# Attention output by PV in two groups of eight heads, with the key tails as tiles of half the rows

## The chip, the cores and the metric

The kernel runs on one core of one Trainium2 chip. The metric is the device time of one launch in microseconds (us). The time before is 628.72 us, the median of three runs (628.15 to 629.51).

## The reference, cut to what matters

32 images become 36 tokens each (a linear layer on patches); 128 text tokens are appended, so that a batch element is a sequence of T = 164 tokens of width 256. Then come a causal attention layer over the whole width and the layer that this change touches:

```
q, k, v = split(layernorm(h) @ W_qkv)            # 16 heads of 16 columns
sim = mean_h(cos(g_h, q_h)); pos = rescaled(sim) > 0.9
x_pos = softmax(q k^T over the 5 registers and pos keys) v
x_neg = softmax(q k^T over the 5 registers and the other keys) v
out[:5]  = (x_pos[:5] + x_neg[:5]) / 2           # the registers: both answers
out[5:]  = x_pos or x_neg, by the class of the query
h + out @ W_proj + b_proj
```

Each query needs the answer of its own class alone, and only the five registers need both. So the kernel computes TQ = T + 5 = 169 query columns per batch element.

## The kernel before, in words

A first phase embeds the tokens, runs the causal attention and leaves q, k (in HBM) and v (in SBUF) for all batch elements. The second phase, `second_phase`, goes through the 32 batch elements with five engines side by side. Each engine's program is written out by hand as a list of stages, and `run_steps` plays the list once per step. A stage with lag 3 works on batch element n = step - 3. Steps 8 to 31 are a loop unrolled by four. Nothing but these lists and the semaphores sets the order.

The 164 keys of a batch element do not fit 128 partitions. The first 128 keys are the main part; the last 36 are the tail. For the tail, two heads (u = 0 and u = 1) share one buffer: head 0's 36 keys lie in rows 0 to 35 and head 1's in rows 64 to 99 (GAP = 64). There are 8 sets of two heads each.

PE's stages in one step, in order (`between` and `BURSTS`, end of the PE program):

- a burst of logits for sets 0 and 1 (`both_sets`, L1160): for each set 12 matmuls. Six (`pA`) give the row maxima of element n = step, six (`pB`) the shifted logits of element step - 2. They are tiles of half the rows: set i's `pB` uses rows from 64*(i%2), and `pA` uses the other half. Set i waits until DVE has reduced `pA` of two sets before (`a_max`), and until ACT has taken `pB` of two sets before (`e_set`).
- in every second step the projection of the odd element's main rows (`project(2)`, L1261), then PV of eight heads (`pv_group`, L1204; turns 2 and 3), then `max_rows` (L1215).
- the burst of sets 2 and 3, then `c1_first` and `c1_tail` (L1224, L1231): transposes of the attention outputs back to query rows, four for the first 128 queries and four for the last 41.
- the burst of sets 4 and 5, then PV of four heads (turn 0), then `c2` (L1240): four transposes of the normed outputs.
- the burst of sets 6 and 7, then `project(0)` (tails of both elements of a pair, in the one kind of step) and PV of four heads (turn 1), and `project(1)` (main rows of the even element, in the other kind of step).

PV of a head is two float32 matmuls that accumulate in `pO`: the values (`vm`, 32 columns: 16 value columns, a column of ones for the softmax denominator, the rest unused) are the weights, `em` = exp(logits) streams 169 columns. Four heads lie side by side in the array's columns (`32*q`). In the trace, a float32 matmul of PV or of the projections has two records.

The other engines: ACT makes `em` (`e_set`, L1318), copies `pO` to `os` (`os_copy`, L1306) and the c2 result to `of` (`of_copy`, L1312). DVE makes the maxima (`a_max`, L1378), the reciprocals of the denominators (`denominators`, L1387), the norms (`norm`, L1396) and the residual sums (L1411, L1414). POOL adds the register columns (`registers`, L1030), which `project(0)` and `project(1)` wait for, and lays out `vm`. SP issues the loads and stores.

Of the kernel before, what the change touches and what calls it, by code (L numbers as in the profile page):

```python
# [87 lines left out]
def fusion_program(nc, xt, txt, w_tok, b_tok, a_wqt, a_wkt, a_wv, f_wqkv, f_wqt, f_g, f_wp, f_bp, consts, consts16, out):  # L88
# [9 lines left out]
    with ExitStack() as whole:  # L98
# [21 lines left out]
        early = sb("early", [P, 4 * GH * (TQ + T)], F16)  # L120
        ident = con[:, C_ID:C_ID + P]
        keep = (con, ident16, ident, h0, ht, wv2, wp, bp, vall, parts_of_sim, spread, regs, cls, ones2, blank, early)
# [54 lines left out]
def first_phase(nc, block, sem, keep, scratch, xt, txt, w_tok, b_tok, a_wqt, a_wkt, a_wv, f_wqkv, f_wqt, f_g, f_wp, f_bp, consts, consts16):  # L177

    con, ident16, ident, h0, ht, wv2, wp, bp, vall, parts_of_sim, spread, regs, cls, ones2, blank, early = keep
    with ExitStack() as ctx:  # L180
# [78 lines left out]
        st_reg = sem("st_reg")  # L259
# [23 lines left out]
        def _(sp):  # L283
# [32 lines left out]
            def load_h(n, k, half):  # L316
# [44 lines left out]
            def keep_rows(n, k, half):  # L361
                sp.wait_ge(s["x2t_lo"], 2 * n + 2)
                dst = rows_of_pair(vall, n)
                if isinstance(n, int) and n == VORDER[0]:
# [5 lines left out]
                           (0, 1, late_weights), (1, 1, first_queries), (LASTV - 2, 1, load_stack(0)), (LASTV - 1, 1, load_stack(1)), (LASTV - 1, 1, load_stack(2)),  # L370
# [240 lines left out]
        def _(act):  # L611
# [11 lines left out]
            def split_w2(n, k, half):  # L623
                act.wait_ge(ld_w3, 48)
# [262 lines left out]
    return s, ended, ld_stack, st_reg, st_x, v_out, va_ready, nrm_ready, class_step  # L887


def second_phase(nc, block, first, keep, scratch, out):  # L890

    con, ident16, ident, h0, ht, wv2, wp, bp, vall, parts_of_sim, spread, regs, cls, ones2, blank, early = keep
    s1, ended, ld_stack, st_reg, st_x, v_out, va_ready, nrm_ready, class_step = first
    with ExitStack() as ctx:
# [17 lines left out]
        os_ = sb("os", [P, 4, TQ])  # L912
        rd = sb("rd", [P, 2, H])
        on = sb("on", [P, 2, D])
        OFW = KC * TQ + 24
# [54 lines left out]
        def _(pool):  # L970
            first_ended(pool)
            blanks = [(of[j][:, KC * TQ:OFW], 0.0) for j in range(2)]
            blanks += [(on[:, 1, :], 0.0)]
# [51 lines left out]
            def registers(n, k, half):  # L1025

                pool.wait_ge(s["of_copied"], n + 1)
                pool.sem_inc(s["pool_turn"], 1)
                o3 = of[k % 2][:, 0:KC * TQ].rearrange("p (c t) -> p c t", c=KC)
                pool.tensor_tensor(o3[:, :, 0:REG], o3[:, :, 0:REG], o3[:, :, T:TQ], ALU.add).then_inc(s["of_ready"], 1)  # L1030
# [66 lines left out]
        def _(pe):  # L1097
# [35 lines left out]
            pe.wait_ge(s["set_up"], POOL_SETUP)  # L1133
            pe.wait_ge(s["dve_set_up"], DVE_SETUP)
# [56 lines left out]
            def pv_group(a, turn):  # L1191
                def emit(n, k, half):
                    if turn == 0:
                        pe.wait_ge(s["vm_ready"], 3 * n + 3)
                        pe.sem_inc(s["pe_turn"], 1)
                    if turn % 2 == 0:
                        need(pe, s["os_ready"], 2 * n - 1 + turn // 2)
                    pe.wait_ge(s["e_ready"], NG * n + 4 * (turn // 2) + 3 + turn % 2)
                    for part in range(2):
                        for q in range(4):  # L1200
                            h = 4 * a + q
                            g, u = (h % GH) // 2, h % 2
                            e0 = (2 if part else u) * TQ
                            mm = pe.matmul(pO[32 * q:32 * q + 32, turn // 2, (turn % 2) * TQ:(turn % 2 + 1) * TQ],  # L1204
                                           vm[k][:, part * VP + 17 * h:part * VP + 17 * h + 32], em[:, 2 * g + h // GH, e0:e0 + TQ],
                                           start=(part == 0), stop=(part == 1), skip_group_check=True)
                    mm.then_inc(s["pv_done"], 1)
                return emit

# [7 lines left out]
            def c1_first(n, k, half):  # L1217
# [5 lines left out]
                for a in range(4):  # L1223
                    mm = pe.transpose(pX[:, 0, a * P:(a + 1) * P], os_[:, a, 0:P], ident)  # L1224
# [25 lines left out]
            def project(part):  # L1250
                def emit(n, k, half):
# [5 lines left out]
                    for b in range(2) if part == 0 else (part - 1,):  # L1257
                        w, t, at = (GAP if b == 0 else TAIL, P, GAP * b) if part == 0 else (P, 0, 0)
                        dst = pX[at:at + w, 1, 0:D] if part == 0 else pX[:, 0, b * D:(b + 1) * D]
                        for c in range(KC):  # L1260
                            mm = pe.matmul(dst, of[b][:, c * TQ + t:c * TQ + t + w], wp[:, c, :], start=(c == 0), stop=(c == KC - 1))  # L1261
# [18 lines left out]
        def _(act):  # L1280
# [199 lines left out]
```

## Time and profile before

| | |
|---|---|
| median of 3 runs | 628.72 us |
| the profiled execution's own time | 628.8 us |
| its span | 627.0 us |
| mean granted TensorE clock | 0.978 |
| PE busy (matmuls) | 572.1 us, 91% of the span |
| DVE busy | 425.1 us, 68% |
| ACT busy | 330.2 us, 53% |
| POOL busy | 140.1 us, 22% |

The span is what the profiler sees from the first to the last instruction; 1.8 us of the execution's own time lie around it. A row of the timeline gives the start, then the time from the first start to the last end of the records that it merges, then engine, line, operation, output<-input, weights rows*columns, the streamed shape, and their number. Square brackets hold idle time of the engine just ahead and what ended it. Rows of two overlapping operations run side by side. The second phase's steps run from about 318 us to the end.

### The profile page before, as it was taken

The numbers are of one execution on the slowest core, as the hardware profiler recorded it, in microseconds if no ns is written. First come the engines' busy times: TensorE is split into PE (matmuls) and PEld (weight loads), VectorE is DVE, ScalarE is ACT, GpSimd is POOL, SyncE is SP. The second block draws the span as 40 slices with busy tenths as digits, with TensorE's granted clock in tenths as the row PEclk, the third lists the DMA queues.
The fourth block names the chain that finished last, engine by engine and source line by source line (L and its number), as shares of the span: only waits on it lengthen the run. The fifth ranks groups of instructions, "written<-read, shape, count | busy, mean of one in ns | idle before, by whom it ended". The sixth has DMA issues, their size and how long they took to land.

```text
span 627.0 us, 24589 instructions
## 1 busy us (share of the span) xinstructions
PE 572.1 (91%) x8737; PEld 407.2 (65%) x8737; DVE 425.1 (68%) x1084; ACT 330.2 (53%) x795; POOL 140.1 (22%) x348
## 2 busy tenths in 40 slices
PE   4777899999999999988998999999999999999996
PEld 3655677777777777656765666666666666666663
DVE  0236778887888888765157777777777777777731
ACT  0015346566556565542337666666665666566661
POOL 4010112112111213212012232223323222332220
PEclk8978999999999999989998999999999999999998
DMA  7741145344444433584301222222222222222100
GB/s 237 226 125 30 52 98 88 89 108 102 97 106 105 87 81 73 116 143 95 50 2 42 89 86 65 77 89 84 78 74 89 73 69 74 90 83 69 50 25 22
DMA packets 66970, 53.94 MB, mean 86 GB/s; under 512 B 44296, under 2 KB 56200, under 8 KB 66920
## 3 DMA queue, kind: packets, MB, share of 16 engines
q1 hardware_dynamic: 66920, 53.27, 33.4%
q8 instruction: 32, 0.52, 0.4%
q14 instruction: 18, 0.15, 0.1%
HBM read 30.19 MB, written 18.19 MB: 77 GB/s over the span
## 4 chain that ended last, share of the span: by engine, by line
PE 72%; DVE 12%; issue 5%; ACT 5%; DMA 2%; POOL 2%; SPq 1%; DVEq 0%; ACTq 0%; POOLq 0%
PE pO L1204 14%; PE pP L473 11%; PE pX L1261 8%; PE pB L1160 6%; PE pP L443 3%; PE pV L473 3%; PE pS L473 3%; PE pO L165 3%; PE pB L165 3%; PE pX L1224 3%; PE pX L1240 3%; PE pT L480 3%; DVE mx L1378 2%; ACT os L1306 2%; PE pX L1231 2%
## 5 line engine op out<-in xcount | busy, mean ns | idle before, releaser
L1378 DVE TENSOR_REDUCE mx<-pA 128x3 f32<-128x492 f32 x256 | 159.3, 663 | 79.7 <-PE pA L1160 78.9
L1318 ACT ACTIVATE em<-pB 128x507 f32<-128x507 f32 x256 | 137.8, 589 | 38.9 <-PE pB L1160 38.7
L1204 PE MATMUL pO<-em,vm 128*32 128x169 f32 x2048 | 94.5, 313 | 1.1
L1160 PE MATMUL pB<-early 51*64 51x169 f16 (+1 forms) x1536 | 85.9, 239 | 4.7 <-DVE mx L1378 2.4
L1160 PE MATMUL pA<-early 50*64 50x164 f16 (+1 forms) x1536 | 84.0, 237 | 0.0
L1160 PEld LDWEIGHTS pB<-early 51*64 51x64 f16 (+1 forms) x1536 | 53.5, 102 | 37.9 <-issue 37.6
L1204 PEld LDWEIGHTS pO<-em,vm 128*32 128x32 f32 x2048 | 58.2, 110 | 26.6 <-issue 16.0
L473 PE MATMUL pP<-x2t,wqk 128*128 128x328 f16 x384 | 60.0, 307 | 4.3 <-DVE x2t L837 2.7
L1261 PE MATMUL pX<-wp,of 128*128 128x256 f32 (+2 forms) x256 | 55.0, 408 | 3.1 <-POOL of L1030 2.2
L1160 PEld LDWEIGHTS pA<-early 50*64 50x64 f16 (+1 forms) x1536 | 51.9, 104 | 1.7 <-issue 1.7
L473 PEld LDWEIGHTS pP<-x2t,wqk 128*128 128x128 f16 x384 | 35.7, 98 | 25.5 <-issue 5.5
L395 POOL TENSOR_SCALAR ve<-mv 128x3 f32<-128x3 f32 x32 | 6.3, 198 | 186.9 <-DVE mv L784 186.6
L1306 ACT ACTIVATE os<-pO 128x338 f32<-128x338 f32 x64 | 28.4, 444 | 26.5 <-PE pO L1204 25.9
L1261 PEld LDWEIGHTS pX<-wp,of 128*128 128x128 f32 (+2 forms) x256 | 30.4, 161 | 17.5 <-POOL of L1030 6.3
L473 PE MATMUL pV<-wvs,x1t 128*128 128x256 f16 (+2 forms) x384 | 39.7, 274 | 0.0
L681 ACT ACTIVATE qsq<-pP 128x656 f32<-128x656 f32 x16 | 11.5, 718 | 50.4 <-PE pP L473 50.4
L443 PE MATMUL pP<-wt,early 128*128 128x256 f32 x108 | 30.1, 442 | 8.2 <-DMA early<-xt 5.0
L1030 POOL TENSOR_TENSOR of<-of 128x10 f32<-128x10 f32 x32 | 6.8, 212 | 133.0 <-ACT of L1312 133.0
L473 PEld LDWEIGHTS pV<-wvs,x1t 128*128 128x128 f16 (+2 forms) x384 | 31.1, 101 | 7.0 <-issue 3.4
L789 DVE TENSOR_SCALAR x<-h,mv,rs 128x256 f32 (+1 forms) x64 | 23.9, 416 | 13.0 <-POOL rs L397 13.0
L480 PE MATMUL pT<-con,x 128*128 128x128 f32 (+1 forms) x192 | 26.5, 274 | 6.6 <-DVE x L789 6.6
L1396 DVE SCALAR_TENSOR_TENSOR on<-pX,con,rd 128x256 f32<-128x256 f32 x64 | 30.7, 480 | 2.3
(170 smaller groups left out, 989.9 us busy)
## 6 DMA issues: line engine op xcount, KB each, us to landing
q_stack<-qhl SPq DMA_DIRECT2D x64, 84.5 KB, 3.2
k_stack<-khl SPq DMA_DIRECT2D x64, 82.0 KB, 4.5
early<-k_stack SPq DMA_DIRECT2D x64, 82.0 KB
early<-q_stack SPq DMA_DIRECT2D x56, 89.8 KB
vall<-x2t SPq DMA_DIRECT2D x15, 328.0 KB, 4.6
out<-ot SPq DMA_DIRECT2D x16, 256.0 KB
early<-xt SPq DMA_DIRECT2D x9, 384.0 KB, 4.2
h<-txt SPq DMA_DIRECT2D x16, 184.0 KB
```

The source lines that it names most:

```text
L165: mm = pe.matmul(dst, x[:, i, c, b * T + t:b * T + t + w], wv2[:, j, c, :], start=(m == 0), stop=(m == len(terms) - 1), skip_group_check=True)
L443: mm = pe.matmul(pP[:, n % 2, 0:D], xi[n % 3][:, c, :], wt[:, c, :], start=(c == 0), stop=(c == KE - 1))
L473: mm = pe.matmul(dst, lhs(i, c), rhs(j, c), start=(m == 0), stop=(m == len(terms) - 1), skip_group_check=True)
L480: mm = pe.transpose(pT[:, c, j * P:j * P + w], x[0:w, j, c * P:(c + 1) * P], ident[0:w, 0:w])
L789: dve.tensor_scalar(x[0:w, j, :], rows(n, j), mv[0:w, j, 0:1], rs[0:w, j:j + 1], ALU.subtract, ALU.mult).then_inc(s[ready], 1)
L1160: mm = pe.matmul(bank[c][GAP * m:GAP * m + w, u * rw:(u + 1) * rw], left[k][at:at + rows, slot * lw + c0:slot * lw + c0 + w], right[k][at: ...
L1204: mm = pe.matmul(pO[32 * q:32 * q + 32, turn // 2, (turn % 2) * TQ:(turn % 2 + 1) * TQ], vm[k][:, part * VP + 17 * h:part * VP + 17 * h + ...
L1261: mm = pe.matmul(dst, of[b][:, c * TQ + t:c * TQ + t + w], wp[:, c, :], start=(c == 0), stop=(c == KC - 1))
L1306: nc.scalar.activation(os_[:, i::2, :], pO[:, i, 0:2 * TQ].rearrange("p (a t) -> p a t", a=2), ACT.Copy).then_inc(s["os_ready"], 1)
L1318: nc.scalar.activation(em[:, i, :], pB[i % 2][:, 0:3 * TQ], ACT.Exp).then_inc(s["e_ready"], 1)
L1378: dve.tensor_reduce(mx[k % 2][:, 3 * first:3 * first + 3], pA[first % 2][:, 0:3 * T].rearrange("p (u t) -> p u t", t=T), AX_X, ALU.max).th ...
L1396: dve.scalar_tensor_tensor(out=on[0:r, i, :].rearrange("p (h d) -> p h d", h=H), in0=t4[:, :, 0:16], scalar=con[0:r, C_HALF + i:C_HALF + i ...
```

## The change: what it does

PV goes from four groups of four heads to two groups (G = 0, 1) of eight. In a group, eight main matmuls come first, in four column tiles of all 128 rows. Then come eight tail matmuls, each on the 36 rows of its own head alone (rows from 0 or from 64) instead of on all 128 rows. Heads u = 0 and u = 1 write to different banks of `pO`. Group 0 stands where turn 0 stood; turn 1's place after the burst of sets 6 and 7 is empty; group 1 stands where turns 2 and 3 stood.

The last 41 queries of both groups are copied side by side into a new buffer `ost` (columns 0 and 64), which takes a second ACT instruction per copy. `c1_tail` then has two transposes of 105 columns instead of four of 41, the tail norms work on 105 rows of 8 heads instead of 41 rows of 16, and `c2` has three transposes instead of four. The order of heads in the output changes, so the projection weights `wp` are loaded in permuted pieces (eight DMAs) at a later step, with two small DMAs for a column of halves.

```diff
             def output_weights(n, k, half):
+                rows = f_wp.rearrange("(G s d) c x -> c s d G x", G=2, d=DH)
+                for u in range(2):
+                    for q in range(4):
+                        at = 64 * u + DH * q
+                        sp.dma_start(wp[at:at + DH, :, :], rows[q % 2, 2 * (q // 2) + u]).then_inc(ld_wp, 16)
+                for e in range(2):
+                    sp.dma_start(halves[GAP * e:GAP * e + GAP, :], consts[0:GAP, C_HALF:C_HALF + 2]).then_inc(ld_wp, 16)
...
-                           (0, 1, late_weights), (1, 1, first_queries), ...
+                           (0, 1, late_weights), (3, 1, output_weights), (1, 1, first_queries), ...
...
-            def pv_group(a, turn):
+            def pv_group(G):
                 def emit(n, k, half):
-                    if turn == 0:
+                    if G == 0:
                         pe.wait_ge(s["vm_ready"], 3 * n + 3)
-                    if turn % 2 == 0:
-                        need(pe, s["os_ready"], 2 * n - 1 + turn // 2)
-                    pe.wait_ge(s["e_ready"], NG * n + 4 * (turn // 2) + 3 + turn % 2)
-                    for part in range(2):
+                    need(pe, s["os_ready"], 2 * n + G)
+                    pe.wait_ge(s["e_ready"], NG * n + 4 * G + 4)
+                    for u in range(2):
                         for q in range(4):
-                            h = 4 * a + q
-                            mm = pe.matmul(pO[32 * q:32 * q + 32, turn // 2, (turn % 2) * TQ:(turn % 2 + 1) * TQ],
-                                           vm[k][:, part * VP + 17 * h:part * VP + 17 * h + 32], em[:, 2 * g + h // GH, e0:e0 + TQ],
+                            head(G, u, q, k, False)
+                    for q in range(4):
+                        for u in range(2):
+                            mm = head(G, u, q, k, True)
                     mm.then_inc(s["pv_done"], 1)
+            def head(G, u, q, k, tail):
+                rows, e0 = (slice(GAP * u, GAP * u + TAIL), 2 * TQ) if tail else (slice(0, P), u * TQ)
+                return pe.matmul(pO[32 * q:32 * q + 32, u, G * TQ:(G + 1) * TQ], vm[k][rows, ...], em[rows, 2 * g + c, e0:e0 + TQ], ...)
...
-                for a in range(4):
-                    mm = pe.transpose(pX[0:QTAIL, 1, a * P:(a + 1) * P], os_[:, a, P:TQ], ident)
+                for u in range(2):
+                    mm = pe.transpose(pX[0:TT, 1, u * P:(u + 1) * P], ost[:, u, 0:TT], ident)
...
-                for i, c0 in ((1, P), (0, 0)):
-                    for c in range(KC):
-                        mm = pe.transpose(pX[:, 0, c * TQ + c0:c * TQ + c0 + P], on[:, i, c * P:(c + 1) * P], ident)
+                for c in range(KC):
+                    pe.transpose(pX[:, 0, c * P:(c + 1) * P], on[:, 0, c * P:(c + 1) * P], ident)
+                mm = pe.transpose(pX[:, 0, OFT:OFT + TT], on[0:TT, 1, 0:P], ident[0:TT, 0:TT])
...
-            between = {0: [(4, B, project(2)), (3, B, pv_group(1, 2))], 1: [(3, B, pv_group(3, 3)), (1, B, max_rows)],
-                       2: [(3, B, c1_first), (3, B, c1_tail)], 4: [(2, B, pv_group(0, 0))], 5: [(3, B, c2)],
-                       6: [(3, B, project(0))], 7: [(2, B, pv_group(2, 1)), (3, B, project(1))]}
+            between = {0: [(4, B, project(2)), (3, B, pv_group(1))], 1: [(1, B, max_rows)], 2: [(3, B, c1_first), (3, B, c1_tail)],
+                       4: [(2, B, pv_group(0))], 5: [(3, B, c2)], 6: [(3, B, project(0))], 7: [(3, B, project(1))]}
...
-                    nc.scalar.activation(os_[:, i::2, :], pO[:, i, 0:2 * TQ].rearrange("p (a t) -> p a t", a=2), ACT.Copy)
+                    nc.scalar.activation(os_[:, 2 * G:2 * G + 2, :], pO[:, :, G * TQ:G * TQ + P], ACT.Copy)
+                    nc.scalar.activation(ost[:, :, GAP * G:GAP * G + QTAIL], pO[:, :, G * TQ + P:(G + 1) * TQ], ACT.Copy)
...
-            between = {1: [(1, B, mt_copy), (3, B, os_copy(1))], 5: [(3, B, of_copy)], 7: [(2, B, os_copy(0))]}
+            between = {1: [(3, B, os_copy(1)), (1, B, mt_copy)], 5: [(3, B, of_copy)], 6: [(2, B, os_copy(0))]}
...
+            SHAPES = ((P, H), (TT, GH))               # rows and heads of the main and of the tail norms
```

On PE, between the burst of sets 4 and 5 and that of sets 6 and 7, before:

```order
L1160 MATMUL pA<-early 41x164 x2
L1194 ISA
L55 ISA
L1204 MATMUL pO<-em,vm 32x169 x8
L1240 MATMUL pX<-con,on 128x128 x4
L55 REGISTER_ALU
L1160 MATMUL pB<-early 64x169 x2
```

And of the change:

```order
L1175 MATMUL pA<-early 41x164 x2
L1210 ISA
L55 REGISTER_ALU
L1227 MATMUL pO<-em,vm 32x169 x16
L1258 MATMUL pX<-con,on 128x128 x2
L1259 MATMUL pX<-con,on 128x105
L55 REGISTER_ALU
L1175 MATMUL pB<-early 64x169 x2
```

PV has 16 matmuls here instead of 8, and the transposes behind it are three instead of four.

On PE, from the end of the burst of sets 6 and 7, past the burst of sets 0 and 1, to PV, before:

```order
L1261 MATMUL pX<-wp,of 64x256 x2
L1261 MATMUL pX<-wp,of 36x256 x2
L1204 MATMUL pO<-em,vm 32x169 x8
L55 ISA
...
L1160 MATMUL pA<-early 41x164 x2
L1261 MATMUL pX<-wp,of 128x256 x2
L1198 REGISTER_ALU
L1204 MATMUL pO<-em,vm 32x169 x8
L1198 REGISTER_ALU
L1204 MATMUL pO<-em,vm 32x169 x8
```

And of the change:

```order
L1280 MATMUL pX<-wp,of 64x256 x2
L1280 MATMUL pX<-wp,of 36x256 x2
L55 ISA
...
L1175 MATMUL pA<-early 41x164 x2
L1280 MATMUL pX<-wp,of 128x256 x2
L55 REGISTER_ALU
L1212 REGISTER_ALU
L1227 MATMUL pO<-em,vm 32x169 x16
```

The block of eight PV matmuls between the two bursts is gone; the block after them still has 16.

On ACT, between the second and the third `em` of a step, before:

```order
L1318 ACTIVATE em<-pB 128x507
L1296 REGISTER_ALU
L1299 ACTIVATE mr<-pX 24x128
L1304 REGISTER_ALU
L1306 ACTIVATE os<-pO 128x2x169
L1316 REGISTER_ALU
L1318 ACTIVATE em<-pB 128x507
```

And of the change:

```order
L1336 ACTIVATE em<-pB 128x507
L1322 REGISTER_ALU
L1324 ACTIVATE os<-pO 128x256
L1325 ACTIVATE ost<-pO 128x2x41
L1314 REGISTER_ALU
L1317 ACTIVATE mr<-pX 24x128
L1334 REGISTER_ALU
L1336 ACTIVATE em<-pB 128x507
```

The copy of `pO` is two instructions and stands ahead of the copy `mr` instead of behind it.

## Rows read from the trace of the kernel before

**Rows 1.** Busy time of each engine by stretches; us, then count; last columns clock, DMA.

```profile
327.40:336.40 9.00, 6.13 (x133) 3.45 (x130) 5.77 (x12) 6.71 (x12) 1.36 (x4) 0.81 0.01 2
...
345.00:588.00 243.00, 229.18 (x4883) 156.31 (x4887) 183.60 (x365) 150.10 (x323) 68.28 (x162) 1.00 0.26 79
```

**Rows 2.** PE timeline over two steps: start, first start to last end, operation.

```profile
440.80 0.26 PE L1160 MATMUL pB<-early 51*64 51x169 f16 x2
...
441.81 1.08 PE L1261 MATMUL pX<-wp,of 128*64 128x256 f32 x8
442.81 0.79 PE L1204 MATMUL pO<-em,vm 128*32 128x169 f32 x16
443.53 0.26 PE L1160 MATMUL pB<-early 51*64 51x169 f16 x2
...
443.77 0.23 PE L1160 MATMUL pB<-early 51*64 51x169 f16 x1
...
444.09 1.13 PE L1261 MATMUL pX<-wp,of 128*128 128x256 f32 x4
445.15 1.36 PE L1204 MATMUL pO<-em,vm 128*32 128x169 f32 x32
446.32 0.22 PE L1215 MATMUL pX<-ident,mh 128*24 128x128 f16 x1
446.47 0.26 PE L1160 MATMUL pB<-early 51*64 51x169 f16 x2
...
447.54 0.63 PE L1224 MATMUL pX<-con,os 128*128 128x128 f32 x4 [0.43 <-ACT os L1306]
448.00 0.60 PE L1231 MATMUL pX<-con,os 128*41 128x128 f32 x4
448.53 0.26 PE L1160 MATMUL pB<-early 51*64 51x169 f16 x2
...
449.22 0.78 PE L1204 MATMUL pO<-em,vm 128*32 128x169 f32 x16
449.93 0.66 PE L1240 MATMUL pX<-con,on 128*128 128x128 f32 x4
450.51 0.26 PE L1160 MATMUL pB<-early 51*64 51x169 f16 x2
...
450.94 0.26 PE L1160 MATMUL pB<-early 51*64 51x169 f16 x2
...
451.29 0.78 PE L1204 MATMUL pO<-em,vm 128*32 128x169 f32 x16
452.00 1.13 PE L1261 MATMUL pX<-wp,of 128*128 128x256 f32 x4
453.06 0.26 PE L1160 MATMUL pB<-early 51*64 51x169 f16 x2
...
454.95 0.26 PE L1160 MATMUL pB<-early 51*64 51x169 f16 x2
```

**Rows 3.** DVE timeline, second of these steps.

```profile
446.97 1.25 DVE L1378 TENSOR_REDUCE mx<-pA 128x3 f32<-128x492 f32 x2 [1.28 <-PE pA L1160]
...
449.57 1.23 DVE L1378 TENSOR_REDUCE mx<-pA 128x3 f32<-128x492 f32 x2
```

**Rows 4.** Groups of DVE by line and shape: busy us, mean ns, idle before.

```profile
L1396 DVE SCALAR_TENSOR_TENSOR on<-pX,con,rd 41x256 f32<-41x256 f32 x32 | 15.2, 476 | 1.1
```

**Rows 5.** ACT timeline, the copies ahead of the transposes.

```profile
446.69 0.27 ACT L1299 ACTIVATE mr<-pX 24x128 f16<-24x128 f16 x1 [1.52 <-PE pX L1215]
446.87 0.43 ACT L1306 ACTIVATE os<-pO 128x338 f32<-128x338 f32 x1
```

**Rows 6.** Groups of ACT by line and shape: a copy of 256 elements.

```profile
L658 ACT ACTIVATE vt<-pV 100x256 f32<-100x256 f32 x16 | 6.0, 378 | 0.0
```

**Rows 7.** SP's queue in the first phase, around the step of the new loads.

```profile
52.40 0.36 SPq L304 DMA_DIRECT2D h_tok<-early  x1
68.95 0.32 SPq L326 DMA_DIRECT2D h<-h_tok  x1
```

More of the change, by code:

```diff
@@ L120, in fusion_program @@
         early = sb("early", [P, 4 * GH * (TQ + T)], F16)
+        halves = sb("halves", [P, 2])
         ident = con[:, C_ID:C_ID + P]
-        keep = (con, ident16, ident, h0, ht, wv2, wp, bp, vall, parts_of_sim, spread, regs, cls, ones2, blank, early)
+        keep = (con, ident16, ident, h0, ht, wv2, wp, bp, vall, parts_of_sim, spread, regs, cls, ones2, blank, early, halves)
         def sem(name):
@@ L177, in first_phase @@
 def first_phase(nc, block, sem, keep, scratch, xt, txt, w_tok, b_tok, a_wqt, a_wkt, a_wv, f_wqkv, f_wqt, f_g, f_wp, f_bp, consts, consts16):
-    con, ident16, ident, h0, ht, wv2, wp, bp, vall, parts_of_sim, spread, regs, cls, ones2, blank, early = keep
+    con, ident16, ident, h0, ht, wv2, wp, bp, vall, parts_of_sim, spread, regs, cls, ones2, blank, early, halves = keep
     with ExitStack() as ctx:
@@ L886, in first_phase @@
     ended = [(m, 64 * NPAIR // 2) for m in st_q + st_k] + [(m, 16 * NPAIR // 2) for m in st_x]
-    return s, ended, ld_stack, st_reg, st_x, v_out, va_ready, nrm_ready, class_step
+    return s, ended, ld_stack, ld_wp, st_reg, st_x, v_out, va_ready, nrm_ready, class_step
 def second_phase(nc, block, first, keep, scratch, out):
-    con, ident16, ident, h0, ht, wv2, wp, bp, vall, parts_of_sim, spread, regs, cls, ones2, blank, early = keep
-    s1, ended, ld_stack, st_reg, st_x, v_out, va_ready, nrm_ready, class_step = first
+    con, ident16, ident, h0, ht, wv2, wp, bp, vall, parts_of_sim, spread, regs, cls, ones2, blank, early, halves = keep
+    s1, ended, ld_stack, ld_wp, st_reg, st_x, v_out, va_ready, nrm_ready, class_step = first
     with ExitStack() as ctx:
@@ L911, in second_phase @@
         vm = [sb(f"vm{j}", [P, 2 * VP]) for j in range(4)]
-        os_ = sb("os", [P, 4, TQ])
+        os_ = sb("os", [P, 4, P])
+        ost = sb("ost", [P, 2, P])
         rd = sb("rd", [P, 2, H])
         on = sb("on", [P, 2, D])
-        OFW = KC * TQ + 24
+        OFT, OFW = KC * P, KC * P + 2 * GAP
+        TT = GAP + QTAIL
         of = [sb(f"of{j}", [P, OFW]) for j in range(2)]
@@ L971, in _ @@
             first_ended(pool)
-            blanks = [(of[j][:, KC * TQ:OFW], 0.0) for j in range(2)]
-            blanks += [(on[:, 1, :], 0.0)]
+            blanks = [(of[j][:, OFT + TT:OFW], 0.0) for j in range(2)]
+            blanks += [(ost[:, :, :], 1.0)]
             for i, (t, value) in enumerate(blanks):
@@ L991, in values @@
                 p, b = pair_of(n, half, k), k % 2
-                need(pool, s["pv_done"], 4 * (n - 3))
+                need(pool, s["pv_done"], 2 * (n - 3))
                 pool.wait_ge(va_ready, 2 * p + 4 if isinstance(n, int) and p < VORDER[0] else 2 * NPAIR)
@@ L1028, in registers @@
                 pool.sem_inc(s["pool_turn"], 1)
-                o3 = of[k % 2][:, 0:KC * TQ].rearrange("p (c t) -> p c t", c=KC)
-                pool.tensor_tensor(o3[:, :, 0:REG], o3[:, :, 0:REG], o3[:, :, T:TQ], ALU.add).then_inc(s["of_ready"], 1)
+                main, tails = (of[k % 2][:, at:at + KC * w].rearrange("p (c t) -> p c t", c=KC) for at, w in ((0, P), (OFT, GAP)))
+                pool.tensor_tensor(main[:, :, 0:REG], main[:, :, 0:REG], tails[:, :, TAIL:QTAIL], ALU.add).then_inc(s["of_ready"], 1)
             run_steps(pool, [(1, B, values), (3, B, biased), (3, B, registers), (0, B, negate)], 0, *LOOP, NSTEP, 4)
@@ L1311, in of_copy @@
                 act.wait_ge(s["c2_done"], n + 1)
-                nc.scalar.activation(of[k % 2][:, 0:KC * TQ], pX[:, 0, 0:KC * TQ], ACT.Copy).then_inc(s["of_copied"], 1)
+                nc.scalar.activation(of[k % 2][:, 0:OFT + TT], pX[:, 0, 0:OFT + TT], ACT.Copy).then_inc(s["of_copied"], 1)
             def e_set(i):
```

49 lines of the change are left out of this document (25 added, 24 removed).

## The prediction

> **What bounds the kernel now.** I read the chain of waits first: in the second phase it runs almost wholly through PE, with short passages through ACT, POOL and DVE. The busy times say the same: from 345 to 588 us PE works 229.18 of 243 us at a granted clock of 1.00, DVE 183.60 and ACT 150.10 [rows 1]. So a shorter PE program should shorten the step, except where PE already waits. The PE timeline shows where that is [rows 2]: 0.43 us ahead of the first transposes (for ACT's copy of `pO`); ahead of set 7's logits (450.51 to 450.94 us, where the two sets of an unhindered burst start 0.24 us apart, 443.53 and 443.77); and ahead of the tail projection (441.81). Set 7 waits for DVE: its reductions begin at 446.97 and the last of the row ends at 449.57 + 1.23 = 450.80 without idle time before it [rows 3].
>
> Steps come in two kinds. I call the start of the burst of sets 2 and 3 zero. The kind with one projection goes [rows 2]: 1.07 us to c1 (447.54), 0.99 to the next burst (448.53), 0.69 to PV (449.22), 0.71 to c2 (449.93), 0.58 to the burst of sets 6 and 7 (450.51), 0.78 to PV turn 1 (451.29), 0.71 to the projection (452.00), 1.06 to the burst of sets 0 and 1 (453.06), and 1.89 to the end of the step (454.95): 8.48 us. The kind with two projections has the tail projection 1.01 us after the burst of sets 6 and 7 starts (440.80 to 441.81) and PV turn 1 behind it (442.81 to 443.53).
>
> **Prices on PE.** A PV block of 16 records (8 matmuls) lasts 0.78 us from first start to last end, one of 32 lasts 1.36 [rows 2]. Sixteen more records thus cost 0.58 us: four rounds of four tiles, 0.145 us each. From the start of a block of 16 to the next operation it is 0.71 us, that is 0.13 more than its four rounds: the price of a change of tile shape. Four transposes take 0.46 us (447.54 to 448.00), 0.115 each.
>
> The change puts eight tail tiles side by side. No row shows float32 tiles of half the rows. The nearest is the logits' burst: 12 matmuls, each 0.23 to 0.26 us long, in 0.24 us from start to start, on two row halves times two column halves. So tiles on different halves of the rows do run together. If eight do, a group's 16 tail records are two rounds, 0.29 us; if only four do, four rounds, 0.58. I take 0.29, since the logits row is the nearest, and keep 0.58 for a rival.
>
> The change from 128-row to 64-row tiles inside a group is not in the trace either. It costs between 0 (no gap lies between the 128-column transposes and the 41-column ones at 448.00) and 0.13, the step out of PV; I take 0.13. The Trainium skill ("TensorEngine Tiling (Array Packing)", Key Properties) says that changing the tiling mode drains the TensorE. That speaks against this change, which adds such switches, and it agrees with the 0.13 us behind PV, though no run here shows this very switch. By that rule the sum below stands; without a drain inside a group it would be lower by 0.26 us a step.
>
> **The change part by part, per step.**
> - PV turn 1 goes: -0.71 (-0.72 in the other kind).
> - In the one-projection kind the projection then comes right behind the burst and must wait for POOL's register sums: 1.01 us after the burst starts, by the other kind, where it stands so today, instead of 0.78: +0.23. The copy `of` has 361 elements instead of 338: +0.02 in both kinds.
> - PV group 0 grows from four rounds to four and two, with one more change of tiles: +0.29 + 0.13 = +0.42.
> - PV group 1 goes from eight rounds to four and two, with two changes of tiles (one inside, one ahead of `max_rows`, which had PV's shape): -0.29 + 0.26 = -0.03.
> - c1 loses two transposes: -0.23. c2 loses one, and its third streams 105 columns instead of 128: -0.115 - 0.02 = -0.13.
> - The wait ahead of c1. Today ACT does `mr` and then `os`: 446.69 to 446.87 + 0.43 = 447.30, 0.61 us [rows 5]. In the change `os` comes first, as two instructions. 256 elements take 0.378 [rows 6]; 82 take less than `mr`'s 0.27 and, on a line through 256 and 338 elements (0.43), about 0.23, a value I take; they overlap by about 0.10 as `mr` and `os` do: 0.51. It also need not wait for `max_rows`, about 0.04. So c1 may start 0.14 earlier after PV, and the 0.13 by which `max_rows` and the burst come later lies inside the wait: -0.27 of the 0.43. If the small copy cost as much as `mr`, 0.04 would be lost.
> - DVE's tail norm takes 128 elements a row instead of 256, on 105 rows instead of 41, where it takes 0.476 us now [rows 4]. Its price lies between no gain (or a small loss, if more rows cost anything) and half, 0.24; I take the middle, 0.12 off. That comes off DVE's stretch to set 7: 450.94 - 446.47 = 4.47 becomes 4.35. PE alone would be there at 0.80 + 0.76 + 0.74 + 1.13 + 0.45 + 0.25 = 4.13 (the 0.74 has 0.05 for a wait of set 5 on DVE: +0.05). So set 7 waits still, its burst ends near 4.70, and the projection, at 3.88 + 1.03 = 4.91, hides that. If the norm gained nothing, that cover would hold too.
> - Without PV turn 1 the next burst comes sooner, 1.56 us after set 7 (4.91 + 1.00 - 4.35). DVE needs two reductions before that burst's second set: 1.25 us, and 0.14 to hand over, from about set 7 on. It fits by 0.2 to 0.4 us. ACT's copy of group 0 now stands ahead of the last `em`; that leaves about as little.
> - The ten new loads stand in SP's queue between 52.40 and 68.95 us, where it is idle for 16 us [rows 7]; at 0.36 us an issue they take 3.6. The weights are first needed in the second phase. So they cost nothing, and if that gap were shut, 4 us at most.
>
> One-projection kind: -0.71 + 0.23 + 0.02 + 0.42 - 0.03 - 0.23 - 0.13 - 0.27 + 0.05 = -0.65. Two projections: -0.72 + 0.02 + 0.42 - 0.03 - 0.23 - 0.13 - 0.27 + 0.05 = -0.89. Mean -0.77 us. 32 elements pass; I count 31, since the first steps run at a low clock and wait for DVE. That makes -24 us. The profiled execution took 628.8 us (span 627.0 and 1.8 around it), the same as the median of 628.72 within 0.1: 604.8, so **605 us**.
>
> **Rivals.**
> 1. Tail tiles run four at a time. For it: no row shows float32 on half the rows. Against: the logits. Both groups lose 0.29: -0.77 + 0.58 = -0.19 a step, 6 us, 623.
> 2. The place of PV turn 1 turns into waiting. It covered DVE's and ACT's work on sets 6 and 7, and the margins left are 0.2 to 0.4 us. If half of the 0.71 comes back as waits of the next burst, the gain is 0.77 - 0.36 = 0.41, 13 us, 616. For it: PE waits for DVE at set 7 already. Against: DVE has 183.60 of 243 us of work.
> 3. Slower: the clock. The granted clock was 0.81 from 327.40 to 336.40, where PE worked 6.13 of 9.00 us with waits between, so some of it ran at the lower of the two levels, 1.2 instead of 2.4 GHz [rows 1]. The change thins PE's work. A step has some 7.7 us of it; at the lower level it takes that much more. The gain of 24 us is gone once three steps in 32 run so; with four it is 628.8 - 24 + 31 = 636. Against: by my sum the step shrinks with the work, waits stay near 0.6 us in 8.3, and today's 6% of idle time keeps 1.00.
> 4. Nothing to be seen: waits take all of it, 628 to 629.
>
> **How the numbers follow.** Forecast 0.66 (its own range 597 to 613: 8 us lower without the drain inside the groups, 8 higher if a third of the gain goes into waits), rival 1 0.12, rival 2 0.14, rival 3 0.04, rival 4 0.04. The range 597 to 620 leaves out rivals 1, 3 and 4 for the most part. About 0.2% (1.3 us) is what a measurement can tell from no change; faster 0.92, same 0.04, slower 0.04.
>
> **What would show it.** Right: the block of 32 tail and main records of a group takes some 1.1 us to the next operation; the burst of sets 0 and 1 starts right behind a projection; transposes fall to 9 a step; steps of 8.2 to 8.3 us; clock 1.00 in the loop. Wrong: tail records starting in rounds of four; a wait of set 1 for DVE or ACT; a granted clock below 1.00 after 345 us.

## The result and the profile after

The changed kernel takes 619.1 us in the median of 4 runs (615.6 to 621.0), against 628.85 us for the kernel before beside it: ratio 0.985 (0.982 to 0.988), 9.7 us less where 24 were forecast. The profiled execution took 620.5 us; its span is 618.7 us, its mean granted clock 0.965 (before 0.978).

By stretches (us, then the busy time of PE, PEld, DVE, ACT and POOL with counts, the granted clock, the DMA share and GB/s), the stretch of [rows 1] first, then the first steps and the end:

```profile
327.40:336.40 9.00, 6.13 (x140) 3.44 (x135) 4.93 (x12) 5.86 (x11) 1.36 (x4) 0.83 0.01 2
345.00:588.00 243.00, 229.54 (x5031) 142.56 (x5027) 183.94 (x379) 157.63 (x393) 71.87 (x168) 0.99 0.28 80
...
336.00:345.00 9.00, 8.23 (x139) 5.04 (x135) 5.89 (x12) 5.48 (x13) 3.34 (x6) 0.50 0.23 65
345.00:380.00 35.00, 33.76 (x692) 20.59 (x685) 24.46 (x50) 21.58 (x55) 10.27 (x24) 0.92 0.29 79
380.00:590.00 210.00, 197.39 (x4359) 122.93 (x4359) 160.89 (x332) 137.65 (x343) 62.19 (x146) 1.00 0.28 80
...
590.00:618.00 28.00, 20.73 (x310) 11.89 (x300) 6.00 (x18) 12.08 (x30) 3.60 (x8) 0.85 0.08 26
```

The same stretches of the kernel before, its end included:

```profile
336.00:345.00 9.00, 8.67 (x193) 5.79 (x189) 6.58 (x13) 6.29 (x14) 4.33 (x9) 0.98 0.23 70
345.00:380.00 35.00, 33.68 (x722) 22.91 (x723) 27.05 (x54) 22.64 (x48) 9.68 (x24) 1.00 0.28 83
590.00:627.00 37.00, 29.18 (x474) 19.00 (x474) 12.11 (x30) 16.28 (x35) 6.23 (x12) 0.95 0.10 29
```

Both kernels wait alike up to 336 us: PE is busy for 6.13 of 9.00 us in both, and the mean granted clock is 0.81 before and 0.83 after. These are PE's waits in the changed kernel (idle time in square brackets); the kernel before has the same three.

```profile
329.18 0.26 PE L1175 MATMUL pB<-early 51*64 51x169 f16 x2 [1.08 <-issue]
331.20 0.26 PE L1175 MATMUL pB<-early 51*64 51x169 f16 x2 [1.14 <-DVE mx L1396]
332.54 0.26 PE L1175 MATMUL pB<-early 51*64 51x169 f16 x2 [0.44 <-DVE mx L1396]
```

Behind them the clock falls in both kernels, at 332.9 us before and at 333.3 us after. The kernel before is back at the higher level after 3.4 us (0.98 from 336 to 345 us). The changed one stays at the lower level for 17.1 us (0.50 from 336 to 345 us). From 350.4 us until its last steps its clock is 1.00, as forecast for the loop.

I count by the transposes of the row maxima, one per step, numbered from 0 (number n stands in the kernel's step n + 1). The changed kernel is 0.38 us behind the kernel before in step 0 and 5.25 us behind in step 3; it gains steadily from there, and is 8.10 us ahead in step 31 and 8.28 at the end. So the 28 steps from 3 to 31 give 13.35 us, 0.48 each; the first steps lose 5.25 (0.38 of it ahead of their waits); the end gives nothing.

The PE timeline that answers to [rows 2] (start, first start to last end, operation; idle time ahead and what ended it):

```profile
442.94 1.08 PE L1280 MATMUL pX<-wp,of 128*64 128x256 f32 x8 [0.38 <-POOL of L1044]
...
444.51 1.13 PE L1280 MATMUL pX<-wp,of 128*128 128x256 f32 x4
445.57 1.23 PE L1227 MATMUL pO<-em,vm 128*32 128x169 f32 x32
...
446.73 0.23 PE L1235 MATMUL pX<-ident,mh 128*24 128x128 f16 x1
446.88 0.26 PE L1175 MATMUL pB<-early 51*64 51x169 f16 x2
...
447.66 0.63 PE L1244 MATMUL pX<-con,os 128*128 128x128 f32 x4
448.13 0.38 PE L1251 MATMUL pX<-con,ost 128*105 128x128 f32 x2
448.46 0.26 PE L1175 MATMUL pB<-early 51*64 51x169 f16 x2
...
448.90 0.26 PE L1175 MATMUL pB<-early 51*64 51x169 f16 x2
...
449.26 1.23 PE L1227 MATMUL pO<-em,vm 128*32 128x169 f32 x32
450.43 0.44 PE L1258 MATMUL pX<-con,on 128*128 128x128 f32 x2
450.70 0.26 PE L1259 MATMUL pX<-con,on 105*128 105x105 f32 x1
450.88 0.26 PE L1175 MATMUL pB<-early 51*64 51x169 f16 x2
...
451.91 1.13 PE L1280 MATMUL pX<-wp,of 128*128 128x256 f32 x4 [0.39 <-POOL of L1044]
452.97 0.26 PE L1175 MATMUL pB<-early 51*64 51x169 f16 x2
```

Both PV groups now last 1.23 us. The projection waits 0.38 us for POOL in both kinds of step. The burst of sets 4 and 5 is uneven: its second set starts 0.44 us after the first (448.46 and 448.90), where 0.24 is usual.

The mean stages of these steps, from the starts of such rows in 10 or 11 steps of each kind, change after less before (one-projection kind, two-projection kind), in us:

| place | forecast | measured |
|---|---|---|
| PV turn 1 gone, the projection's wait, longer `of` | -0.46, -0.70 | -0.45, -0.69 |
| PV group 0 | +0.42 | +0.45 |
| PV group 1 with `max_rows` | -0.03 | 0.00 |
| transposes c1 | -0.23 | -0.21 |
| transposes c2 | -0.13 | -0.14 |
| burst of sets 2 and 3 up to c1 (the wait) | -0.27 | -0.18, -0.23 |
| burst of sets 4 and 5 | +0.05 | +0.13, +0.17 |
| burst of sets 0 and 1 | 0 | +0.08, 0 |
| sum | -0.65, -0.89 | -0.32, -0.65 |

The steps themselves went from 8.44 to 8.11 and from 9.66 to 9.01 us.

### The profile page after: what moved, and what is told of

Read it like the earlier page. It is cut to its first block, busy times and chain, and to the rows that moved or that the text cites. A ratio compares the mean times of both kernels' runs of the same rounds, so it can differ in the third digit from the quotient of the medians.

```text
span 618.7 us, 24466 instructions
## 1 busy us (share of the span) xinstructions
PE 563.4 (91%) x8641; PEld 385.4 (62%) x8641; DVE 417.7 (68%) x1084; ACT 331.9 (54%) x859; POOL 139.5 (23%) x348
## 4 chain that ended last, share of the span: by engine, by line
PE 75%; DVE 9%; ACT 5%; issue 5%; POOL 2%; DMA 2%; SPq 1%; DVEq 0%; POOLq 0%; ACTq 0%
PE pO L1227 13%; PE pP L484 11%; PE pB L1175 9%; PE pX L1280 9%; PE pX L1244 3%; PE pP L454 3%; PE pV L484 3%; PE pS L484 3%; PE pB L167 3%; PE pO L167 3%; PE pT L491 3%; ACT of L1330 2%; PE pX L1258 2%; PE pA L1175 2%; DVE x L800 2%
## 5 line engine op out<-in xcount | busy, mean ns | idle before, releaser
L1336 ACT ACTIVATE em<-pB 128x507 f32<-128x507 f32 x256 | 142.0, 592 | 34.7 <-PE pB L1175 34.4
L1175 PE MATMUL pB<-early 51*64 51x169 f16 (+1 forms) x1536 | 92.3, 243 | 5.7 <-DVE mx L1396 2.2
L1175 PE MATMUL pA<-early 50*64 50x164 f16 (+1 forms) x1536 | 90.2, 241 | 0.0
L1227 PE MATMUL pO<-em,vm 128*32 128x169 f32 (+1 forms) x2048 | 81.6, 322 | 0.0
L1175 PEld LDWEIGHTS pB<-early 51*64 51x64 f16 (+1 forms) x1536 | 55.8, 104 | 38.9 <-issue 30.2
L1280 PE MATMUL pX<-wp,of 128*128 128x256 f32 (+2 forms) x256 | 56.4, 413 | 12.7 <-POOL of L1044 12.7
L1227 PEld LDWEIGHTS pO<-em,vm 128*32 128x32 f32 (+1 forms) x2048 | 40.9, 109 | 31.5 <-issue 24.8
L1324 ACT ACTIVATE os<-pO 128x256 f32<-128x256 f32 x64 | 24.8, 387 | 30.1 <-PE pO L1227 30.1
L1330 ACT ACTIVATE of<-pX 128x361 f32<-128x361 f32 x32 | 15.1, 473 | 35.4 <-PE pX L1259 35.4
L491 PE MATMUL pT<-con,x 128*128 128x128 f32 (+1 forms) x192 | 26.5, 274 | 6.6 <-DVE x L800 6.6
```

What stands on the lines that cost most here:

```text
L491: mm = pe.transpose(pT[:, c, j * P:j * P + w], x[0:w, j, c * P:(c + 1) * P], ident[0:w, 0:w])
L1175: mm = pe.matmul(bank[c][GAP * m:GAP * m + w, u * rw:(u + 1) * rw], left[k][at:at + rows, slot * lw + c0:slot * lw + c0 + w], right[k][at: ...
L1227: return pe.matmul(pO[32 * q:32 * q + 32, u, G * TQ:(G + 1) * TQ], vm[k][rows, tail * VP + 17 * h:tail * VP + 17 * h + 32], em[rows, 2 * g ...
L1280: mm = pe.matmul(dst, of[b][:, first + c * step:first + c * step + w], wp[:, c, :], start=(c == 0), stop=(c == KC - 1))
L1324: nc.scalar.activation(os_[:, 2 * G:2 * G + 2, :], pO[:, :, G * TQ:G * TQ + P], ACT.Copy)
L1330: nc.scalar.activation(of[k % 2][:, 0:OFT + TT], pX[:, 0, 0:OFT + TT], ACT.Copy).then_inc(s["of_copied"], 1)
```

## The experiments

The open questions: is it the clock that takes back the first steps, and if so, do the waits bring it down or the thinner PE work; and what holds the bursts in the loop. Each ratio is against runs of the kernel before on the same chip, between them.

**The changed kernel again**, as the mark for the others.

> The changed kernel once more, to be the yardstick of this set. Theory A (part of the gain is lost to the clock: after the waits of the second phase's first steps PE runs at 1.2 GHz for 17 us instead of 3.4, and for 11 us at the end instead of 6; and the steps of the loop gain 0.5 us instead of 0.77 because set 5 waits for DVE): 615 to 621 us, and the runs with the higher mean granted clock are the shorter ones. Rival B (the time is lost in the loop alone): the spread of the runs has nothing to do with the clock.

Measured: 620.97 us, 0.990 (0.988 to 0.993), where the first set gave 0.985: the same kernel differs by half a per cent between two sets. Its clock repeats the pattern, 0.50 from 336 to 345 us, with 13.7 us at the lower level; from step 0 to step 3 it loses 3.6 us on the kernel before. One part of the expectation did not hold: the shorter of its runs are not those with the higher mean clock (618.66 us at 0.968, 620.85 at 0.972).

```profile
336.00:345.00 9.00, 8.22 (x135) 4.83 (x127) 6.06 (x12) 5.30 (x13) 3.34 (x6) 0.50 0.23 65
```

**Tail matmuls on all rows.** Everything else as in the change.

```diff
-                rows, e0 = (slice(GAP * u, GAP * u + TAIL), 2 * TQ) if tail else (slice(0, P), u * TQ)
+                rows, e0 = slice(0, P), (2 if tail else u) * TQ
```

> The tail matmuls go over all 128 rows again (four tiles at a time), all else as in the changed kernel. Both theories: a PV group takes 8 rounds and no inner change of tiles, 1.29 us to the transposes and 1.17 to the row maxima, instead of 1.16 and 1.16: 0 to 0.13 us a step more, at most 4 us. Theory A (waits at the start bring the clock down, whatever the tiles are): the low stretch from 333 us stays about 17 us long, 619 to 623 us in all. Rival C (the half-row tiles themselves keep the clock down once it is low): the stretch is about 3.4 us long as before the change, the end too, and the time is 610 to 615 us.

Measured: 623.57 us, 0.995 (0.993 to 0.997). In the loop a PV block lasts 1.40 instead of 1.23 us, and a step some 0.23 us longer (6.5 us from step 3 to 31, where at most 4 were expected). So tiles of half the rows are worth 0.23 us a step: most of it behind group 0, the rest in the wait ahead of c1, since group 1 ends later. But in the first steps it is the other way round; stretches and PV blocks of this run:

```profile
327.00:336.00 9.00, 6.13 (x128) 3.72 (x129) 4.86 (x11) 5.64 (x10) 1.37 (x4) 0.81 0.01 3
336.00:345.00 9.00, 7.27 (x195) 5.13 (x187) 6.71 (x14) 6.28 (x16) 3.56 (x7) 1.00 0.22 63
...
338.40 1.40 PE L1227 MATMUL pO<-em,vm 128*32 128x169 f32 x32
342.11 1.39 PE L1227 MATMUL pO<-em,vm 128*32 128x169 f32 x32
```

and of the changed kernel:

```profile
337.94 0.35 PE L1175 MATMUL pB<-early 51*64 51x169 f16 x2 [0.18 <-issue]
338.50 2.10 PE L1227 MATMUL pO<-em,vm 128*32 128x169 f32 x32
...
344.17 2.10 PE L1227 MATMUL pO<-em,vm 128*32 128x169 f32 x32
...
348.01 2.08 PE L1280 MATMUL pX<-wp,of 128*128 128x256 f32 x4
```

After the same waits, full-row tails are back at full clock by 336 us, though PE is busy for only 7.27 of 9.00 us. With half-row tails PE has no gap after 338 us and yet runs PV at 2.10 us a block instead of 1.23, and the projection at 2.08 instead of 1.13. The lower level lasts 3.4 us here, as rival C had it; the whole time, 623.57 us, lies above C's 610 to 615, because of the dearer loop.

**Half rows in the loop, full rows in the steps written out around it.** The same edit, where the step is not one of the loop.

```diff
+                rows, e0 = (slice(0, P) if whole else slice(GAP * u, GAP * u + TAIL), 2 * TQ) if tail else (slice(0, P), u * TQ)
```

> The changed kernel with full-row tails in the steps outside the unrolled loop alone (the first eight and the last four), half-row tails in the loop. Theory C (half-row tiles keep the clock down once the waits have brought it down): the low stretch at the start lasts 3.4 us as with full rows everywhere, and the loop keeps its 0.24 us a step: 614 to 616 us. Rival (the half rows in the loop matter, or the low clock comes from the other parts of the change): 13 to 17 us low, 620 us.

Measured: 617.21 us, 0.983 (0.980 to 0.985). That is 1.2 us above the range expected, but the kernel before took 1.2 us more beside these runs than beside the changed kernel run again; 0.9825 of that set's 626.77 us is 615.8, inside the range. The clock in 336 to 345 us is 1.00:

```profile
336.00:345.00 9.00, 7.27 (x184) 5.14 (x173) 6.98 (x14) 6.55 (x18) 3.57 (x7) 1.00 0.23 63
```

Step 3 comes 2.7 us earlier than in the changed kernel run again, and this lead stays the same to the end. All five traces of half-row tails without unread matmuls (the change, the change run again, and three of the runs below) are at 0.50 from 336 to 345 us and at the lower level for 13.7 to 17.1 us; the two with full rows at that place have 3.4 us. Full rows also give PE more to do there (1.40 instead of 1.23 us a block at full clock), so these runs do not tell the shape of the tiles from the amount of work.

**No waits in the first steps.** 23 matmuls whose results nobody reads stand where PE waits in the kernel's steps 1 and 2.

```diff
+            def filler(count):
+                def emit(n, k, half):
+                    for r in range(count):
+                        pe.matmul(pX[:, 0, 0:D], ident16[:, :], wv2[:, r % 2, 0, :], start=True, stop=True, skip_group_check=True)
+                return emit
+            for i, lag, count in ((7, 1, 8), (1, 2, 8), (3, 2, 3), (7, 2, 4)):
+                between.setdefault(i, []).append((lag, 1, filler(count)))
```

> The changed kernel with 23 matmuls of 256 columns, whose results nobody reads, at four places of the second phase's second and third step, where PE waits for DVE. Theory A: PE keeps its clock there, the low stretch from 333 us goes or falls to 3.4 us: about 6 us less than the changed kernel, 613 us. Rival C: the clock falls all the same as soon as the first half-row tiles come, no gain or a loss of 1 us: 619 to 620 us.

Measured: 612.73 us, 0.978 (0.975 to 0.981): 8.2 us less than the changed kernel beside it. The clock does not fall before the last steps (603.8 us):

```profile
327.00:336.00 9.00, 7.88 (x201) 4.61 (x189) 6.33 (x10) 7.04 (x14) 1.52 (x6) 1.00 0.13 32
336.00:345.00 9.00, 8.67 (x207) 5.69 (x204) 6.88 (x14) 6.63 (x18) 3.57 (x7) 1.00 0.27 78
```

Step 3 comes 6.3 us earlier than in the changed kernel run again, but 1.9 of these are there in step 0 already, ahead of the first unread matmul. Counted from step 0, the fill gives 4.4 us up to step 3 and 6.7 in the whole trace. So the waits bring the clock down, and half-row tails, once it is down, go with its staying there. Work that does nothing is worth 7 to 8 us.

**The same fill in the kernel before.**

> The kernel before with the same 23 unread matmuls at the start of the second phase. Its own low stretch there lasts 3.4 us. Theory A (waits at the start bring the clock down; half-row tiles keep it down): the stretch goes and the kernel gains about 1.7 us, 625 us; the distance to the changed kernel with the same matmuls (612.7 us) is then what the loop alone is worth, 12 us. Rival (the unread matmuls help by something else than the clock, the same in both kernels): it gains 8 us, 619 us.

Measured: 635.09 us, 1.015 (1.011 to 1.019), slower; two of its six runs took 641 us. The clock stays at 1.00 in the first steps. From step 0 to step 18 it gains 0.9 us on the kernel before, half of the 1.7 expected, where the same fill gives 5.5 us in the changed kernel. So the rival, the same gain in both kernels, falls up to there. Then PE stops inside the loop:

```profile
492.94 0.26 PE L1160 MATMUL pB<-early 51*64 51x169 f16 x2 [4.14 <-issue]
495.72 0.35 PE L1160 MATMUL pA<-early 50*64 50x164 f16 x2 [2.12 <-issue]
```

The second gap lies inside a burst, behind no wait. The queue of instruction loads has 41 packets in this run and 32 in the kernel before; the nine more lie between 480 and 530 us:

```profile
q8 instruction: 9, 0.15, 1.3%
```

Behind the first gap the clock is at the lower level for 6.8 us too. So the time of the whole run can't tell the fill's worth for the kernel before: a delay of 7.9 us, beside which code was being loaded, hides it. Why the added code makes loads come there and not in the changed kernel with the same fill (32 packets), stays open.

**The move alone.** The kernel before, with PV turn 1 right behind turn 0 and nothing else changed.

```diff
-                       2: [...], 4: [(2, B, pv_group(0, 0))], 5: [(3, B, c2)],
-                       6: [(3, B, project(0))], 7: [(2, B, pv_group(2, 1)), (3, B, project(1))]}
+                       2: [...], 4: [(2, B, pv_group(0, 0)), (2, B, pv_group(2, 1))], 5: [(3, B, c2)],
+                       6: [(3, B, project(0))], 7: [(3, B, project(1))]}
```

> The kernel before with PV's turn 1 moved directly behind turn 0, ahead of the second transposes, and nothing else changed. By the sum of the prediction, with the waits now seen: -0.71 us for the place that it left, +0.58 for four more rounds ahead of the transposes, +0.12 for the projection that waits for the register sums: 0 a step, 628 to 629 us; then the changed kernel's gain comes from the smaller work. Rival (the gain comes from the move, since the place it goes to lies beside DVE's work): 0.4 us a step, 616 us.

Measured: 627.68 us, 1.001 (0.999 to 1.003). The two turns together last 1.36 us, as group 1 did. Drawing PV together is worth nothing by itself; what the loop gains must come from the tiles, the transposes and the copies.

**Fill at the end too.** The fill of the first steps, and 28 more unread matmuls (into `pA`) between the last steps' waits.

> The changed kernel with unread matmuls at the start, as before, and 28 more in the last steps where PE waits for ACT, DVE and POOL. Theory A: the last 6 to 8 us, which run at the lower clock, keep 2.4 GHz, 2 to 3 us less than with the start alone: 610 us. Rival (the end is bound by the chain of small waits, not by PE's clock): 612 to 613 us.

Measured: 612.08 us, 0.975 (0.972 to 0.977). The low level at the end is gone, but from step 31 to the end the trace gains only 1.0 us over the fill of the start alone (25.5 against 26.5), and the two ratios can hardly be told apart. That is the rival's time: at the end PE often waits, and a lower clock there costs little.

**Shorter reductions.** DVE takes half of each row's keys for the maxima.

```diff
-... pA[first % 2][:, 0:3 * T].rearrange("p (u t) -> p u t", t=T),
+... pA[first % 2][:, 0:3 * T].rearrange("p (u t) -> p u t", t=T)[:, :, 0:T // 2],
```

> The changed kernel with row maxima over 82 of the 164 keys of each row (half of the reduction is left out, so the shifts of the softmax are wrong). A reduction falls from 0.66 to about 0.41 us. Theory D (in the loop, set 5 and in the one kind of step set 1 wait for DVE's reductions): the burst of sets 4 and 5 falls from 0.82 to 0.67 us, some 0.15 to 0.2 us a step, 5 us in all against the changed kernel (621 us in the last set). Rival (they wait for ACT's em): no difference in these places.

Measured: 619.13 us, 0.986 (0.983 to 0.989), the changed kernel's time. The reductions did get shorter, 0.409 instead of 0.664 us (groups of DVE, this run and then the changed kernel):

```profile
L1396 DVE TENSOR_REDUCE mx<-pA 128x3 f32<-128x246 f32 x218 | 81.2, 409 | 84.1 <-PE pA L1175 83.4
```

```profile
L1396 DVE TENSOR_REDUCE mx<-pA 128x3 f32<-128x492 f32 x219 | 136.3, 664 | 49.2 <-PE pA L1175 49.2
```

and the burst of sets 4 and 5 stayed at 0.83 to 0.85 us. My reading that set 5 waits for DVE fell. ACT is left. Its timeline, which answers to [rows 5], has `em` of sets 2 and 3 behind three copies:

```profile
446.90 0.38 ACT L1324 ACTIVATE os<-pO 128x256 f32<-128x256 f32 x1 [1.43 <-PE pO L1227]
447.18 0.24 ACT L1325 ACTIVATE ost<-pO 128x82 f32<-128x82 f32 x1
447.30 0.25 ACT L1317 ACTIVATE mr<-pX 24x128 f16<-24x128 f16 x1
447.46 1.05 ACT L1336 ACTIVATE em<-pB 128x507 f32<-128x507 f32 x2
```

**`mr` by DVE.** The first pair of lines is ACT's list of stages, the second DVE's.

```diff
+                dve.tensor_copy(mr[k % 2][:, :], pM16[0:3 * NSETS, 0:P]).then_inc(s["mt_evac"], 1)
...
-            between = {1: [(3, B, os_copy(1)), (1, B, mt_copy)], 5: ...
+            between = {1: [(3, B, os_copy(1))], 5: ...
...
-            between = {1: [(4, B, residual(0)), (4, B, residual(2))], 3: ...
+            between = {1: [(4, B, residual(0)), (4, B, residual(2)), (1, B, mt_copy)], 3: ...
```

> The changed kernel with one copy moved: the row maxima's `mr` (0.25 us on ACT, just ahead of the em of sets 2 and 3) is made by DVE, behind the odd residual sums and ahead of the reduction of set 2. Nothing is left out. Theory D' (the bursts of sets 4 and 5 grew from 0.69 to 0.82 us because ACT's em of sets 2 and 3 now starts behind two copies and `mr`): em of set 3 ends 0.15 us earlier, the burst of sets 4 and 5 falls from 0.82 to 0.65-0.70 us and the loop's steps by 0.1 to 0.15 us: 615 to 617 us. Rival R (that burst waits for something else, such as a drain between the 128-column transposes and the logits' tiles, which no copy changes): burst stays at 0.80 to 0.83 us, time 618 to 621 us. DVE's copy may cost 0.05 us a step where it delays the reduction of set 2.

Measured: 618.5 us, 0.985 (0.982 to 0.988). The burst falls from 0.82 and 0.83 us to 0.77 and 0.73 (one and two projections), half of what was expected, and a step by 0.03 and 0.10. ACT now starts that `em` 0.43 us after `os` instead of 0.56:

```profile
447.63 0.38 ACT L1318 ACTIVATE os<-pO 128x256 f32<-128x256 f32 x1 [1.43 <-PE pO L1227]
447.91 0.24 ACT L1319 ACTIVATE ost<-pO 128x82 f32<-128x82 f32 x1
448.06 1.08 ACT L1330 ACTIVATE em<-pB 128x507 f32<-128x507 f32 x2
```

**Shorter `em` of sets 2 and 3.**

```diff
+                    w = (2 if i in (2, 3) else 3) * TQ
+                    nc.scalar.activation(em[:, i, 0:w], pB[i % 2][:, 0:w], ACT.Exp)
```

> The changed kernel with the em of sets 2 and 3 over two thirds of their columns (the exponentials of the key tails of four heads are left out; constants stand in their place). Each of the two em is about 0.13 us shorter (0.53 to 0.40 us). Theory D': em of set 3 ends 0.26 us earlier, the burst of sets 4 and 5 falls from 0.82 to 0.57-0.65 us, the loop's step by 0.15 to 0.25 us, time 612 to 615 us. Rival R: burst at 0.80 to 0.83 us, time 618 to 621 us.

Measured: 616.73 us, 0.982 (0.979 to 0.985). Each `em` is 0.16 us shorter:

```profile
L1337 ACT ACTIVATE em<-pB 128x507 f32<-128x507 f32 x166 | 93.4, 597 | 34.7 <-PE pB L1175 34.6
L1337 ACT ACTIVATE em<-pB 128x338 f32<-128x338 f32 x56 | 22.0, 437 | 0.0
```

The burst falls to 0.75 and 0.71 us, not to the 0.57 to 0.65 expected. So ACT's `em` does hold set 5, for about 0.1 us; under it lies a second hold, just behind. The trace points to DVE: set 5 starts 0.18 to 0.22 us after set 3's reduction has ended, and set 7 in the kernel before, which waited for DVE, 0.15 us after its reduction. No run tests it, since the reductions were shortened with `em` as it was.

**Both fills, and `mr` by DVE.**

> The changed kernel with the unread fill matmuls at the start and the end (612.1 us before) and `mr` made by DVE as in the run ahead. If both act by themselves: 612.1 less what the copy's move gives there, by theory D' 3 to 5 us: 607 to 609 us; by rival R 611 to 613 us.

Measured: 611.16 us, 0.974 (0.970 to 0.977): the loop's steps are 0.08 us shorter on the mean, as in the run with `mr` alone, 1 to 2 us in all. Expected were 607 to 609.

**The same with ACT's copies of group 0 behind the last `em`.**

```diff
-            between = {1: [(3, B, os_copy(1))], 5: [(3, B, of_copy)], 6: [(2, B, os_copy(0))]}
+            between = {1: [(3, B, os_copy(1))], 5: [(3, B, of_copy)], 7: [(2, B, os_copy(0))]}
```

> The run with both fills and DVE's `mr` (611.2 us), with ACT's two copies of group 0 moved back behind the last em of a step (set 7), where the kernel before had its copy. Nothing is left out. Rival 2 of the prediction, as narrowed (in the one-projection kind the burst of sets 0 and 1 grew from 0.56 to 0.64 us because the em of set 7 ends later behind those copies): the burst falls back to 0.56 us, a step of that kind by 0.08 us, the time by 1 to 1.5 us, to about 610 us. If DVE's second reduction sets that burst instead: 0.64 us still, time 610.5 to 611.5 us. The copies end no later than now, so PV of group 1 should not be late by it.

Measured: 609.51 us, 0.972 (0.969 to 0.975). The time is as expected, but the burst of sets 0 and 1 stays at 0.63 us, so these copies alone don't hold it. This is the fastest version, 17.5 us under the kernel before beside it; its lead over the run ahead of it (0.972 against 0.974) is within the uncertainty. Its clock at the start:

```profile
327.00:336.00 9.00, 8.13 (x182) 4.97 (x184) 6.09 (x13) 7.38 (x14) 1.60 (x5) 1.00 0.03 10
336.00:345.00 9.00, 8.69 (x209) 5.30 (x207) 7.17 (x16) 6.17 (x15) 4.55 (x11) 1.00 0.30 84
```

## Why the prediction was wrong, point by point

The direction was right, and so were the prices of PE's own work. The forecast was 14 us too low by the medians and 15.7 by the traces (the profiled execution took 1.4 us more than the median). Two things make up the 15.7.

**The first steps (7.5 us).** "32 elements pass; I count 31, since the first steps run at a low clock and wait for DVE." That step failed. It took the first steps as neutral, with a gain of 2.4 us outside the loop (31 times 0.77 less the loop's 28); measured is a loss of 5.1 (5.25 in step 3, 0.2 back at the end). At half the clock, 17.1 us hold 8.5 us less of PE's work than at full clock, and the 3.4 us before 1.7 less. That makes 6.8 us, an estimate, against the 4.9 that the steps 0 to 3 lost; part of it would have been waiting at full clock too. Rival 3, the clock, came true there and not in the loop. I dismissed it with the loop's idle share, and [rows 1] had the place in sight: 6.13 of 9.00 us busy, 0.81. The fill shows it: with those waits filled the clock stays up, and the changed kernel is 8.2 us faster by the medians, 6.7 by the traces from step 0 on. Why the clock stayed down so long with half-row tails is open.

**The loop (8.2 us).** The forecast was 0.77 a step, 21.6 us in 28 steps; these steps gave 13.35. The terms that failed:
- "The 0.74 has 0.05 for a wait of set 5 on DVE": the wait is 0.13 to 0.17 longer, and it is ACT's first. The sum counted what `os` in two parts and ahead of `mr` does for c1, and forgot that `em` of sets 2 and 3 is queued behind all three copies. In the traces PE reaches the burst of sets 4 and 5 0.42 us earlier than before, counted from the transposes of the row maxima, and `em` of set 3 ends only 0.12 us earlier. Both runs that brought `em` forward shortened this burst.
- "So c1 may start 0.14 earlier ... -0.27": -0.18 and -0.23. `ost` takes 0.25 us, not 0.23, and `os` 0.387, not 0.378; c1 waits for both. These sizes explain 0.03 of the miss; the rest is open.
- Set 1 in the one-projection kind, "fits by 0.2 to 0.4 us": the burst grew by 0.08. Neither the shorter reductions nor ACT's copies moved behind `em` gave it back; open.

So rival 2 was right in kind, but mostly in other places than the one it named. These three terms make 0.21 of the 0.28 us by which a step fell short on the mean; the other 0.07 are the small differences of the PV, transpose and projection terms in the table.

**What held.** Eight tail tiles do run side by side: a group's six rounds at 0.145 and two changes of tiles at 0.13 make 1.13 us, and the next operation starts 1.16 after the group. The single records of the changed kernel's groups in the loop show both terms: the eight records of a tail round start within 0.05 us of each other, and the first of them 0.27 us after the last main round began, 0.13 more than from round to round. Rival 1 is out. The Trainium skill ("TensorEngine Tiling (Array Packing)", Key Properties) has a change of tiling mode drain the engine. The trace agrees for this switch, by those 0.13 us. PV turn 1's removal, the projection's wait (1.03 us from the burst's start, as worked out), c1 and c2 came out within 0.03. The later weight loads cost nothing that can be seen: the transposes of step 0 start at 320.8 us, in the run again at 320.3, and before the change at 320.4. The tail norm cost 0.351 instead of 0.476 us, the forecast's 0.12 less.

## What to carry to other kernels

Where waits bring the clock down, ask what the changed work does at that place and not only in the loop: a block may be cheaper at full clock and still keep the engine longer at the lower level. A short stretch of unread matmuls in such waits can be worth as much as a whole rewrite (8.2 us here, and the rewrite 5.8 and 9.7 in two sets), but look at the trace for new code-loading stalls. When a copy is split or moved up on a queue, price the instruction behind it for its own consumer too.

## What was not expected of the hardware

- After the waits of 327 to 336 us, PE with half-row float32 tiles stayed at 0.50 while busy for 8.23 of 9.00 us, and with full-row tiles was at 1.00 while busy for 7.27. The busy times do not compare the work, since the same matmul lasts longer at the lower level (139 records of matmuls lie in the one stretch, 195 in the other). Two runs with full-row tails at that place (all steps, outer steps) agree; why, no run tells.
- Twenty-three more matmuls outside the loop went with nine more instruction loads inside it and a delay of 7.9 us, in the kernel before and not in the changed one.
